# A graph convolution and attention kernel on one core: the context products and the reciprocals' transpose moved from the end of one pair's transposes to the front of the next pair

### Which function is being tuned?

```python
def _gcn_layer(x, adj, W, b):
    support = jnp.einsum('bnf,fh->bnh', x, W)
    return jnp.einsum('bnm,bmh->bnh', adj, support) + b
# block 1: relu(layer 1), relu(layer 2), layer 3
x = _layernorm(x + gcn(x, adj))
# block 2: attention with 8 heads of width 32
scores = jnp.einsum('bhqd,bhkd->bhqk', q, k) * SCALE
scores = scores * (adj_matrix + bond_matrix)[:, None, :, :]   # both are adj
attn = jax.nn.softmax(scores, axis=-1)
ctx = jnp.einsum('bhqk,bhkd->bhqd', attn, v)
x = _layernorm(x + (ctx @ Wo.T + bo))
```

### What was edited?

`PV_LAG` goes from 9 to 11, and the two calls go to the front of the pair. Context products and the transpose of the reciprocals of a step now stand in the pair of slot 4s + 11, an odd pair, ahead of its two transposes, and not in the pair of slot 4s + 9 between transposes and scores. On TensorE they thus stand behind the scores and the jobs of the even pair. VectorE's reading of the two results (`CTX_LAG`) stays where it was, in the pair of slot 4s + 11. No instruction is added or taken away.

```diff
-RINV_LAG, PV_LAG, CTX_LAG, WO_LAG, Y2_LAG, STATS2_LAG, NORM2_LAG = 7, 9, 11, 13, 15, 15, 17
+RINV_LAG, PV_LAG, CTX_LAG, WO_LAG, Y2_LAG, STATS2_LAG, NORM2_LAG = 7, 11, 11, 13, 15, 15, 17
...
                 for p in pairs(b):
                     first, second = 2 * p, 2 * p + 1
+                    context(b, second)
+                    turn_reciprocals(b, second)
                     turn(b, first)
                     out_product(b, second)
                     turn(b, second)
-                    context(b, second)
-                    turn_reciprocals(b, second)
                     scores(b, first)
                     scores(b, second)
```

### What did one profiled run look like?

How to read it: one execution, slowest core, us unless ns; L and a number is a source line. 1 busy time by engine, 2 the same in 40 slices (tenths; PEclk the granted TensorE clock), 3 DMA queues, 4 the chain that set the end, 5 groups by cost and what they waited for, 6 DMA issues and landing times.

```text
span 1216.0 us, 29969 instructions
## 1 busy us (share of the span) xinstructions
PE 1172.0 (96%) x10706; PEld 1010.5 (83%) x10706; DVE 922.1 (76%) x2607; ACT 774.2 (64%) x1764; POOL 331.7 (27%) x906
## 2 busy tenths in 40 slices
PE   6779999999999999999999999999999999999987
PEld 5668888888888888888888888888888888888765
DVE  3547778787777878788787877878777787877776
ACT  3136667667576666666666666766757666666665
POOL 4103132231323223132231413223141322312131
PEclk8889999999999999999999999999999999999989
DMA  6093955919376490946729295591938649093760
GB/s 212 1 163 46 177 85 71 184 31 184 55 145 113 62 189 26 189 64 102 155 47 187 38 179 79 76 182 33 186 49 158 99 65 189 23 140 62 111 99 18
DMA packets 91585, 129.99 MB, mean 107 GB/s; under 512 B 7336, under 2 KB 42288, under 8 KB 91440
## 3 DMA queue, kind: packets, MB, share of 16 engines
q1 hardware_dynamic: 91440, 128.09, 59.2%
HBM read 44.18 MB, written 8.39 MB: 43 GB/s over the span
## 4 chain that ended last, share of the span: by engine, by line
PE 89%; DVE 3%; DMA 3%; ACT 2%; issue 1%; SPq 1%; POOL 0%; POOLq 0%; DVEq 0%; ACTq 0%
PE job L403 43%; PE turn L525 17%; PE ctx_ps L550 10%; PE score L508 9%; PE ctx_ps L578 4%; PE ctx_ps L561 3%; PE job L447 2%; DMA q_stack<-q_l 1%; DVE hids_l L845 1%; PE job L480 1%; ACT y L638 1%; DMA out<-out_sb 1%; DVE hids_h L843 1%; SPq L338 1%; DMA x_in<-in_x 1%
## 5 line engine op out<-in xcount | busy, mean ns | idle before, releaser
L626 ACT ACTIVATE probs<-probs,shift 128x512 f32<-128x512 f32 x512 | 365.8, 717 | 66.0 <-POOL shift L954 65.8
L724 DVE CUSTOM_DVE_ANT_0 probs<-score,mask 128x512 f32<-128x512 f32 x512 | 332.4, 687 | 85.7 <-PE score L508 82.8
L954 POOL TENSOR_SCALAR shift<-rowmax 128x1 f32<-128x1 f32 x512 | 109.6, 214 | 710.6 <-DVE rowmax L724 709.3
L525 PE MATMUL turn<-ident,probs 128*128 128x128 f32 x2048 | 280.6, 274 | 8.4 <-ACT probsT L614 7.4
L525 PEld LDWEIGHTS turn<-ident,probs 128*128 128x128 f32 x2048 | 239.2, 141 | 38.4 <-ACT probs L626 11.0
L614 ACT ACTIVATE probsT<-turn 128x512 f32<-128x512 f32 x384 | 226.1, 589 | 64.7 <-PE turn L525 64.7
L508 PE MATMUL score<-k_stack,q_stack 128*128 128x512 f32 x512 | 185.4, 441 | 8.5 <-DMA q_stack<-q_l 6.3
L550 PE MATMUL ctx_ps<-probsT,v_use 128*32 128x128 f32 x4096 | 139.2, 277 | 0.0
L550 PEld LDWEIGHTS ctx_ps<-probsT,v_use 128*32 128x32 f32 x4096 | 104.6, 110 | 21.9 <-issue 21.8
L648 ACT ACTIVATE prod_h<-job 128x512 fp32r<-128x512 f32 x96 | 57.4, 598 | 86.6 <-PE job L403 86.6
L638 ACT ACTIVATE y<-job,b_cols 128x512 f32<-128x512 f32 x64 | 44.0, 687 | 103.6 <-PE job L403 103.6
(11 more groups left out here) (102 smaller groups left out, 2459.8 us busy)
## 6 DMA issues: line engine op xcount, KB each, us to landing
adj_in<-in_adj SPq DMA_DIRECT2D x16, 1024.0 KB, 16.2
mask<-in_adj SPq DMA_DIRECT2D x64, 256.0 KB, 8.7
k_stack<-k_h SPq DMA_DIRECT2D x64, 256.0 KB, 5.6
k_stack<-k_l SPq DMA_DIRECT2D x64, 256.0 KB, 8.1
q_stack<-q_h SPq DMA_DIRECT2D x64, 256.0 KB, 9.7
q_stack<-q_l SPq DMA_DIRECT2D x64, 256.0 KB, 10.9
x_in<-in_x SPq DMA_DIRECT2D x16, 512.0 KB, 14.7
v_use<-v_new SPq DMA_DIRECT2D x32, 256.0 KB, 12.3
```

Source lines behind the costliest of these rows:

```text
L525: last = pe.transpose(turn_ps[k % 2][:, c * P:(c + 1) * P], probs[:, ring, c * P:(c + 1) * P], ident[:])
L626: act.activation(ring, ring, ACT.Exp, bias=shift[:, k % 8:k % 8 + 1], scale=SCORE_SCALE, accum_out=rowsum[:, step % 2, h:h + 1]).then_inc( ...
L724: dve.tensor_tensor_reduce(probs[:, soft(b, i), :], score_ps[i % 2][:], mask[:, t, :], 1.0, float(np.finfo(np.float32).min), ALU.mult, ALU ...
L954: pool.tensor_scalar(shift[:, h:h + 1], rowmax[:, h:h + 1], -SCORE_SCALE, None, ALU.mult).then_inc(shift_ready, 1)
```

### How long did it take before?

| | before |
|---|---|
| median of 3 runs | 1212.19 us |
| the profiled execution, its own time | 1217.85 us |
| span of the profiled execution | 1216.0 us |
| TensorE matmul (PE) busy | 1172.0 us, 96% |
| TensorE weight load (PEld) busy | 1010.5 us, 83% |
| VectorE (DVE) busy | 922.1 us, 76% |
| ScalarE (ACT) busy | 774.2 us, 64% |
| GpSimd (POOL) busy | 331.7 us, 27% |
| mean granted TensorE clock | 0.987 |
| PE's share of the chain that ended last | 89% |

### What was predicted before the run?

TensorE was taken to bound the kernel, busy for 96% of the span and 89% of the chain of waits. 1212 - 6.5 - 2.5 - 2.5 = 1200.5, so 1201 us, range 1191 to 1210.

### What happened to the run time?

Change in run time: -0.79%.

| | before | after |
|---|---|---|
| median | 1212.19 us (9 runs, 1210.04 to 1217.93) | 1203.18 us (9 runs, 1201.26 to 1207.19) |
| the profiled execution, its own time | 1217.85 us | 1206.65 us |
| span of the profiled execution | 1216.0 us | 1204.8 us |
| PE busy | 1172.0 us | 1166.3 us |
| mean granted TensorE clock | 0.987 | 0.988 |

The ratio of after to before is 0.9921, with a 95% interval of 0.9902 to 0.9939: 9 us less, and between 7 and 12 us by the interval. The two profiled executions lie 11.2 us apart, a little more than the medians.

What follows compares the result with a forecast made beforehand.

Steps and rivals of the forecast that it cites:

- no work changes and only TensorE's gaps can pay: Whole kernel: the change adds and removes no work, so only TensorE's own gaps can pay or cost.
- scores and jobs of even pairs 1.1 us earlier: Every even pair: scores and jobs start 1.1 us earlier on TensorE's clock; the odd pair's transposes, scores and jobs stay.
- First term: Pair 5's jobs: their wait for VectorE's low part of the hidden layer is covered, 0.4 us in 16 graphs, 6.5 us.
- Second term: Transposes waiting 13 times for ScalarE, 7.4 us: earlier even-pair scores feed it sooner, less than half gained, 2.5 us.
- Third term: Context's weight loads, idle 16.8 us in 900: part hides behind a job's longer matmuls, 0.02 us over 128 steps, 2.5 us.
- The way to the other side: Pair 10's projections precede pair 9's transposed-input split: about 1 us in 16 graphs, 1217 us; slower by over 0.5%: 0.06.
- pair 6's jobs still find their sources: Pair 6: jobs start at 610.5 after the move; the last low part, ready then, is needed two products later.
- VectorE has what it needs of the context during the transposes: Odd pairs, during the transposes: VectorE already has what it needs of the context; no size given.

### Why was the prediction right, and where its terms were not?

Main cause of the measured outcome: TensorE sets the pace, and moving the context and the reciprocals' transpose (1.1 us with both) from an even pair of slots to the front of the next odd pair changes which waits they cover. In the steady graphs the large one is the wait of pair 5's jobs for the hidden layer's low part, made from pair 4's job: moving the context of step 0 alone, one of eight, took 7.9 us off the kernel (ratio 0.9935, interval 0.9912 to 0.9957), and 0.52 us off each graph of 72.09 us. At the end of the kernel the same move takes the context out of the loop from transposes to the next scores: moved in the last graph alone it gave 5.0 us (ratio 0.9959). Part of the first was given back by a new wait in pair 10, and the sum is the measured 9 us (ratio 0.9921, interval 7 to 12 us).

The forecast was 1201 us with a range of 1191 to 1210; the kernel took 1203.18 us.

- That no work changes and only TensorE's gaps can pay: right. 10706 matmuls in both, and the gains and losses are all found as waits.
- On TensorE's clock, scores and jobs of even pairs 1.1 us earlier: the way was right, the size a little small. They came 1.27 us earlier, as the junction ahead of the context, 0.18 us, moves with it.
- First term, 6.5 us for the wait of pair 5's jobs for the hidden layer's low part (16 x 0.4 is 6.4): right in mechanism, a little small. The wait cost 0.53 us a graph and not 0.4: from the last matmul before it to the first behind it went 0.55 us where 0.12 is usual, and the next took 0.22 in place of 0.12, while the idle time shown is 0.28. With the one context that covers it moved alone, the kernel gained 7.9 us.
- Second term, 2.5 us for transposes that wait for ScalarE, which earlier scores would feed sooner: right in mechanism, too small, and without the place. All 13 waits of 7.4 us lie behind 1080 us, ten of them in the last graph, which has few jobs and where the context stood in the loop from transposes to the next scores. In the steady graphs there was another stall, 0.27 us in pair 10, hidden in busy time (eight transposes 1.30 us long in place of 1.04). Together they were worth more than forecast: about 0.27 x 13 = 3.5 us steady, and 5.0 us in the last graph.
- Third term, 2.5 us for the context's issue gap behind longer matmuls: wrong, nothing came. The junctions on both sides of the context cost 0.26 us a step before and 0.25 after. This step failed: idle time of the weight load was taken for a cost of TensorE.
- The way to the other side, projections of pair 10 that come too early for the split of the transposed input: it happened, at less than half the size that was named, 0.42 us a graph and not 1 us. With the context of that one step left in its old place each graph took 71.31 us and not 71.74, and the kernel 13.3 us less than before (ratio 0.989, interval 0.9855 to 0.9925). In the forecast this stood as a rival and not as a term. It should have been a term: in the trace of the kernel before, VectorE ends the first half of that split at about 554.4 us, and the projections stood at 555.17, so at 554.07 after a move of 1.1 us.
- That pair 6's jobs still find their sources: right, no such wait of TensorE appeared in the steady graphs. That VectorE has what it needs of the context during the transposes: not so twice in a graph. It stood 25 times, 36.6 us between 200 and 1080 us, for the transposed reciprocals, and not at all before the change; TensorE ran jobs and the context meanwhile and lost nothing by it.
- The total was better than its terms, by luck. Forecast were 6.5 + 2.5 + 2.5 = 11.5 us; the parts come to about 7.9 + 3.5 + 5.0 + 0 - 0.42 x 14 (5.9) = 10.5 us, and 9 were measured. The end of the kernel, worth 5.0 us alone, was in the sum only as part of the second term, and this and the missing loss in pair 10 nearly cancelled. A wait of 1.1 us for the transfer of the queries, new ahead of the last graph, may be part of what is left over; the timings do not resolve it.

The place within the pair counted too. With the context in the same odd pair but behind its transposes, the kernel took as long as before (ratio 0.9998): pair 8 holds only one short job, and the transposes of pair 9 then wait 0.3 us for VectorE's copy, with 0.5 us a graph lost in all. Letting VectorE read the context later did not remove that wait (3.6 us in 12 in both runs) and made the kernel slower (ratio 1.0105), so the wait hangs on TensorE's order, by which it comes to the transposes too early, and not on VectorE standing for the context.

### What carries over to other kernels?

In a kernel bound by one engine, a block of work without urgent readers is a cover: list for each boundary between stages which result is late there and by how much, and put the block where it covers the largest; a uniform move covers some and uncovers others. Here one of eight moves alone brought 7.9 us, all eight together 9, and seven of eight 13.3 (by four timings, interval 9 to 18). Look in which stage a total of waits lies before it is spread over all, and treat the drain, where another chain sets the time, as a term of its own.

### What did the runs show of the hardware?

A stall of TensorE can be absent from its idle time: eight transposes that stood for a copy show as 1.30 us busy without idle time, where eight that did not are 1.04 us. After a wait that shows 0.28 us of idle time, the stage was longer by 0.53 us.

TensorE's granted clock fell in the last graph after TensorE had stood for VectorE, and VectorE for a store: 0.56 from 1178 to 1184 us before and 0.50 from 1169 to 1175 us after, at or near half, so the lower of its two levels, 1.2 and 2.4 GHz. 32 context matmuls took 1.94 us there before, in place of 1.08. With only the last graph's contexts moved it was 1.00 in both windows, from 1167 to 1179 us, though TensorE had stood as long (1.50 us and 1.56). The means over the span, 0.987 to 0.993, hide this.

The weight load ahead of the context showed more idle time after the change (28.5 us against 16.8 in 900 us), and the junctions together took the same: idle time of the weight load beside a running matmul was no measure of the cost.
